# Latent cross-attention with heads in pairs, query weights in four buffers, and a last pair finished by batch

## The diff under test

Heads go in pairs. Unit n is now pair n // 4, batch n // 2 % 2 and head n % 2 of the pair, and two successive units of a batch are weighed together: `weigh(p, k)` puts head 0 on partitions 0 to 63 of `CT` and head 1 on 64 to 127, for half of the key groups at a time (k). So `Pt` exists twice, all four key quarters add up in the same place, and `ctxT`, `wlo`, `normalise` and `project` go by pair: 8 of each in place of 16. The value folds are four, of four heads each, all in stage c. Pool sends the sums of a pair in one transfer and brings them back in two, one for each half.

`front3` gives each batch's queries on one partition half only; ScalarE copies 128 columns, and VectorE's `cross` copies each half to the other. Fronts run two heads ahead (AHEAD), with four `Q`, two `qh` and `qr`, and head 1's front steps 1 and 2 before the first score. The `w128` buffers are four, and SP asks for stage e's weights only behind head 7's. In odd units VectorE copies groups 2 and 3 behind the maximum; ScalarE copies all others. Seven projections stand in the last four units and behind them; the last pair's sums are spread by TensorE (`spread_last`), and it is normalised and projected by batch. `wkv` is loaded once. Ten filler matmuls are added ahead of stage d's layer norm.

```diff
         def ln_tensor(n):
-            busy(bk[6], {1: 11, 4: 8, 5: 9}.get(n, 0))
+            busy(bk[6], {1: 11, 3: 10, 4: 8, 5: 9}.get(n, 0))
...
     def load(sp, w64):
         sp.dma_start(w64[:], a["d_w64"].rearrange("h p n -> p h n")).then_inc(w["w64_in"], 16)
-        for half in range(2):
-            sp.dma_start(wkv[:, :, half, :], a["d_wkv"]).then_inc(w["tail_in"], 16)
+        sp.dma_start(wkv[:], a["d_wkv"]).then_inc(w["tail_in"], 16)
...
         if k == 0:
-            nc.tensor.wait_ge(w["tail_in"], 48)
-        for hh in range(2):
-            h = 2 * k + hh
-            last = nc.tensor.matmul(FB[k][:, hh * D:(hh + 1) * D], wkv[:, h].rearrange("p t d -> p (t d)"), wo[:, h, :], start=True, stop=True)
+            nc.tensor.wait_ge(w["tail_in"], 32)
+        for pair in range(2):
+            for hh in range(2):
+                h = 4 * k + 2 * pair + hh
+                last = nc.tensor.matmul(FB[k][hh * LAT:(hh + 1) * LAT, pair * D:(pair + 1) * D], wkv[:, h, :], wo[:, h, :], start=True, stop=True)
...
+    KV = env["w_d"]["KV"]
+    w128 = env["w_d"]["w128"] + [sb(f"w128{x}", [P, DC * X_K + X_CQ]) for x in (2, 3)]
+    w_in = env["w_d"]["w_in"] + [sem(f"w_in{x}") for x in (2, 3)]
+    RING = len(w128)
...
+    def unit(n):
+
+        hp, b, x = n // (PAIR * B), n // PAIR % B, n % PAIR
+        return PAIR * hp + x, b
...
-        return {UNITS - 2: range(0, 6), UNITS - 1: range(6, 10)}.get(n, ())
+        return {UNITS - 4: (0, 1), UNITS - 3: (2, 3), UNITS - 2: (4,), UNITS - 1: (5,)}.get(n, ())
...
-            env["prefetch"](sp, "d")
             for h in range(2, X_H):
-                sp.wait_ge(f2_mm, h - 1)
-                sp.dma_start(w128[h % 2][:], a["d_w128"][h]).then_inc(w_in[h % 2], 16)
+                if h >= RING:
+                    sp.wait_ge(f2_mm, h - RING + 1)
+                sp.dma_start(w128[h % RING][:], a["d_w128"][h]).then_inc(w_in[h % RING], 16)
+                if h == 2 * RING - 1:
+                    env["prefetch"](sp, "d")
...
+            for hp in range(HP - 1):
+                x = hp % 2
+                pool.wait_ge(rc_done, PAIR * B * (hp + 1))
+                if hp >= 2:
+                    pool.wait_ge(rb_in, 16 * PAIR * (hp - 1))
+                pool.dma_start(spread[x].rearrange("h (q b) -> q h b", b=B), rc[x][:]).then_inc(rc_out, 16)
+                pool.wait_ge(rc_out, 16 * (hp + 1))
+                if hp >= 2:
+                    pool.wait_ge(ev_done, hp - 1)
+                for hh in range(PAIR):
+                    pool.dma_start(recb[x][SIDE[hh], :], spread[x, hh:hh + 1, :].to_broadcast([LAT, TOK])).then_inc(rb_in, 16)
...
             def front3(h):
+
                 pe.wait_ge(rope_done, h + 1)
                 for half in range(2):
-                    last = pe.matmul(FB[:, 0:TOK], wc[:, h, half, :], qr[:, half, :], start=(half == 0), stop=(half == 1))
+                    for b in range(B):
+                        last = pe.matmul(third(h)[SIDE[b], :], wc[:, h, half, :], qr[h % 2][:, half, b * P:(b + 1) * P],
+                                         start=(half == 0), stop=(half == 1))
...
-            def weigh(m):
-                h, b = m // 2, m % 2
-                if b == 0 and h:
-                    pe.wait_ge(ev_done, h)
+            def weigh(p, k):
+
+                hp, b = p // B, p % B
+                if b + k == 0 and hp:
+                    pe.wait_ge(ev_done, hp)
                 q = slice(b * P, (b + 1) * P)
-                for k in range(2):
-                    pe.wait_ge(pt_cp[0], 2 * m + k + 1)
-                    pe.wait_ge(pt_cp[1], 2 * m + k + 1)
+                done = 2 * (PAIR * p + 1) + k + 1
+                pe.wait_ge(pt_cp[0], done)
+                pe.wait_ge(pt_cp[1], done)
+                for g in (2 * k, 2 * k + 1):
                     for j in range(4):
-                        for half in range(2):
-                            last = pe.matmul(CT[half * LAT:(half + 1) * LAT, q], KV[:, b, 4 * k + j, half, :], Pt[2 * k + half][:, j, :],
-                                             start=(k + j == 0), stop=(k == 1 and j == 3))
-                            if b and k == 1 and j == 3:
-                                last.then_inc(pv_mm, 1)
-
-            def project(h):
-                if h == 0:
-                    pe.wait_ge(q_done, X_H)
-                pe.wait_ge(ev_done, h + 1)
+                        for x in range(PAIR):
+                            last = pe.matmul(context(p)[SIDE[x], q], KV[:, b, 4 * k + j, g % 2, :], Pt[x][g][:, j, :],
+                                             start=(g + j == 0), stop=(g == KG - 1 and j == 3))
+                if k and (b or hp == HP - 1):
+                    last.then_inc(pv_mm, 1)
+
...
+            def spread_last():
+
+                pe.wait_ge(rc_done, PAIR * B * HP)
                 for b in range(B):
+                    for x in range(PAIR):
+                        last = pe.matmul(bk[4][SIDE[x], b * P:(b + 1) * P], rc[(HP - 1) % 2][:, x, b:b + 1].to_broadcast([P, LAT]), ident,
+                                         start=True, stop=True)
+                last.then_inc(rl_mm, 1)
...
+            def project_last(b):
+                pe.wait_ge(ev_done, HP + b)
+                pe.matmul(bk[6 + b][:, 0:D], ctxT[:, HP - 1, b * P:(b + 1) * P], wlo[:, HP - 1, :], start=True, stop=True).then_inc(y_mm, 1)
...
-            early["values_tensor"](7)
+            front1(1)
+            front2(1)
             front3(0)
             for n in range(UNITS):
-                h, b = n // 2, n % 2
-                more = h + 1 < X_H
+                x, ahead = n % 2, n // 2 + AHEAD
+                more = ahead < X_H
                 if n:
                     turn(n - 1, 0)
                     turn(n - 1, 1)
                 score(n)
+                if n == 0:
+                    front3(1)
+                if x and n >= 3:
+                    weigh(n // 2 - 1, 1)
                 if n:
                     turn(n - 1, 2)
                     turn(n - 1, 3)
                 if more:
-                    (front3 if b else front1)(h + 1)
+                    (front3 if x else front1)(ahead)
                 for k in y_at(n):
                     project(k)
-                if n:
-                    weigh(n - 1)
-                if more and b == 0:
-                    front2(h + 1)
-            for k in range(10, X_H - 1):
-                project(k)
-            for g in range(KG):
-                turn(UNITS - 1, g)
-            weigh(UNITS - 1)
-            project(X_H - 1)
+                if x == 0 and n:
+                    weigh(n // 2 - 1, 0)
+                if more and x == 0:
+                    front2(ahead)
+            turn(UNITS - 1, 0)
+            turn(UNITS - 1, 1)
+            project(6)
+            weigh(UNITS // 2 - 1, 0)
+            turn(UNITS - 1, 2)
+            turn(UNITS - 1, 3)
+            spread_last()
+            weigh(UNITS // 2 - 1, 1)
+            project_last(0)
+            project_last(1)
 
...
                 if n:
-                    turn(n - 1, range(0 if b else 2, KG))
+                    turn(n - 1, range(2 if x else KG))
...
+                if x and ahead < X_H:
+                    front3(ahead)
+            turn(UNITS - 1, (1, 3))
+            act.wait_ge(ev_done, HP - 2)
+            act.wait_ge(rl_mm, 1)
+            act.copy(recb[(HP - 1) % 2][:], bk[4][:, 0:TOK]).then_inc(rl_cp, 1)
...
+            def cross(h):
+
+                dve.wait_ge(q_own, h + 1)
+                for b in range(B):
+                    last = dve.tensor_copy(Q[h % 4][SIDE[1 - b], 1, :], Q[h % 4][SIDE[b], 0, :])
+                last.then_inc(q_cross, 1)
...
             front1(0)
+            front1(1)
             rotate(0)
+            cross(0)
+            rotate(1)
             for n in range(UNITS):
-                h, b = n // 2, n % 2
-                if b and h + 1 < X_H:
-                    rotate(h + 1)
-                if b and h:
-                    normalise(h - 1)
-                if b == 0 and h:
-                    turn(n - 1)
+                x, ahead = n % 2, n // 2 + AHEAD
+                if x and ahead < X_H:
+                    rotate(ahead)
                 if n:
                     reciprocal(n - 1)
+                if x == 0 and n and n // 2 + 1 < X_H:
+                    cross(n // 2 + 1)
+                if n % 4 == 2 and n > 4:
+                    normalise(n // 4 - 1)
                 for k in range(2):
...
+                if n == 0:
+                    cross(1)
+                if x:
+                    turn(n - 1, (2, 3))
+                elif ahead < X_H:
+                    front1(ahead)
+            def normalise_last(b):
+                q = slice(b * P, (b + 1) * P)
+                dve.wait_ge(pv_mm, HP + b)
+                dve.wait_ge(rl_cp, 1)
```

(54 more changed lines are left out.)

125 lines of the change are left out of this document (49 added, 76 removed).

## The computation

```python
q_hk  = (hidden_q @ Wq.T).reshape(B, S, H, K)                 # K = 128
q_big = _apply_rope(einsum('bshk,hkq->bshq', q_hk, w_kc_q))   # 192
kv_r  = _apply_rope(kv_c)                                     # (B, 2048, 64)
q_r   = einsum('bshq,hqr->bhsr', q_big, W_qr)
k_r   = einsum('bld,hdr->bhlr', kv_r, W_kr)
attn  = softmax(einsum('bhsr,bhlr->bhsl', q_r, k_r), -1)
ctx_c = einsum('bhsl,bld->bhsd', attn, kv_r)                  # (.., 64)
ctx   = einsum('bhsd,hkd->bhsk', ctx_c, w_kc_kv)
x     = x + ctx.reshape(B, S, H * K) @ Wo.T
```

## Where the time went without the edit

| | us |
|---|---|
| median of 3 runs | 836.91 |
| lowest and highest | 836.86, 842.02 |
| the profiled execution's own time | 833.58 |
| its span | 831.8 |
| stage d in it, from about 419.6 | to 681.4 |
| TensorE busy | 728.2 (88%) |
| VectorE busy | 489.2 (59%) |
| ScalarE busy | 402.6 (48%) |

### Its profile

How to read it: one execution, slowest core, us unless ns; L and a number is a source line. 1 busy time by engine, 2 the same in 40 slices (tenths; PEclk the granted TensorE clock), 3 DMA queues, 4 the chain that set the end, 5 groups by cost and what they waited for, 6 DMA issues and landing times. The chain is left out here.

```text
span 831.8 us, 14813 instructions
## 1 busy us (share of the span) xinstructions
PE 728.2 (88%) x5523; PEld 564.2 (68%) x5524; DVE 489.2 (59%) x1171; ACT 402.6 (48%) x1097; POOL 162.6 (20%) x351
## 2 busy tenths in 40 slices
PE   5975657999999989795779999999999988987998
PEld 4864545888888877675546666776667776765655
DVE  1726665768878873633446666666666523884561
ACT  1605798567558555233645555555556422331320
POOL 1011454157547544000000000000000010000000
PEclk9767868999999999697699999999999999999999
DMA  5004312733133112007174121111100016000000
GB/s 207 1 1 168 119 32 65 255 112 109 29 97 112 24 47 63 2 26 156 46 255 79 19 36 19 25 30 19 36 19 14 8 41 270 1 1 0 1 0 13
DMA packets 44279, 53.23 MB, mean 64 GB/s; under 512 B 28880, under 2 KB 34256, under 8 KB 42960
## 3 DMA queue, kind: packets, MB, share of 16 engines
q1 hardware_dynamic: 42928, 50.16, 19.7%
q0 software_dynamic: 1280, 2.12, 2.4%
HBM read 50.90 MB, written 1.36 MB: 63 GB/s over the span
## 5 line engine op out<-in xcount | busy, mean ns | idle before, releaser
L1095 DVE SCALAR_TENSOR_TENSOR b_yc<-b_cpad,b_slab,b_yc 128x256 f32<-128x256 f32 x192 | 90.4, 542 | 18.7 <-ACT b_yc L949 18.5
L1714 ACT COPY d_Pt<-bank 128x512 f32<-128x512 f32 x96 | 51.6, 589 | 99.1 <-PE bank L1644 99.0
L1784 DVE TENSOR_REDUCE d_nm<-scores 128x1 f32<-128x1024 f32 x64 | 75.3, 1219 | 9.4 <-PE scores L1637 9.4
L1725 ACT ACTIVATE d_Pr<-scores,d_negm 128x1024 f32<-128x1024 f32 x64 | 70.7, 1109 | 17.7 <-DVE d_negm L1787 17.7
L1644 PEld LDWEIGHTS bank<-cst,d_Pr 128*128 128x128 f32 x512 | 56.1, 141 | 31.0 <-issue 24.7
L1644 PE MATMUL bank<-cst,d_Pr 128*128 128x128 f32 x512 | 69.2, 278 | 1.9 <-ACT d_Pr L1725 1.1
L700 PE MATMUL bank<-xnT,b_slab 128*128 128x256 f32 x256 | 63.7, 401 | 5.9 <-ACT b_cpad L940 5.9
L1637 PE MATMUL scores<-d_KM,d_Q 64*128 64x512 f32 x256 | 63.6, 615 | 3.9 <-ACT d_Q L1709 3.8
L1657 PE MATMUL bank<-d_Pt,d_KV 128*64 128x128 f32 x1024 | 63.0, 276 | 0.0
L1657 PEld LDWEIGHTS bank<-d_Pt,d_KV 128*64 128x64 f32 x1024 | 55.2, 137 | 10.4 <-issue 10.4
L700 PEld LDWEIGHTS bank<-xnT,b_slab 128*128 128x128 f32 x256 | 50.6, 203 | 14.1 <-issue 7.2
(11 more groups left out here) (339 smaller groups left out, 1515.3 us busy)
## 6 DMA issues: line engine op xcount, KB each, us to landing
b_slab<-in_b_slab SPq DMA_DIRECT2D x16, 520.0 KB, 3.5
b_wz<-in_b_wz SPq DMA_DIRECT2D x16, 256.0 KB, 3.3
b_wo<-in_b_wo SPq DMA_DIRECT2D x16, 256.0 KB, 2.9
d_w<-in_d_w SPq DMA_DIRECT2D x16, 224.0 KB, 2.7
b_DT<-b_cs SPq DMA_DIRECT2D x2, 1536.0 KB, 9.9
f_w<-in_f_w SPq DMA_DIRECT2D x3, 896.0 KB, 9.1
c_w<-in_c_w SPq DMA_DIRECT2D x2, 1024.0 KB, 6.1
d_wo<-in_d_wo SPq DMA_DIRECT2D x1, 2048.0 KB, 11.2
```

The lines of the kernel that those rows point to most:

```text
L1095: dve.scalar_tensor_tensor(yc[x][:, ch], src, tap, yc[x][:, ch], ALU.mult, ALU.add).then_inc(conv_step, 1)
L1714: act.copy(Pt[g][:].rearrange("p j q -> p (j q)"), TP[g % 2]).then_inc(pt_cp[g % 2], 1)
L1725: act.activation(Pr[b][:, keys], scores[:, 2 * k:2 * k + 2, :].rearrange("p g k -> p (g k)"), ACT.Exp, bias=negm[:, b:b + 1], accum_out=su ...
L1784: last = dve.tensor_reduce(nm2[:, b, k:k + 1], scores[:, 2 * k:2 * k + 2, :].rearrange("p g k -> p (g k)"), AX, ALU.max, negate=True)
```

## A guess before measuring

Cross-attention was taken as bound by TensorE; 446.0 + 13 x 14.06 + 7.6 + 7.6 + 6.65 + 14.87 put its end at 665.5, 15.9 less; 833.58 became 817.7, plus 3.3 for the median: 821.0, range 813.5 to 831.

## Measured

The kernel now needs 1.2% less time.

The median of four runs is 827.65 us (826.04 to 832.2) against 837.23 for the kernel before in the same comparison: ratio 0.9879, 95% interval 0.9846 to 0.9912, a gain of 1.2%. The forecast was 821.0, with a range of 813.5 to 831; the median lies 0.85 us inside the 828.5 up to which the prediction called a time faster. The profiled execution took 826.04, its span is 824.2 (before 831.8).

A forecast was written before the change was run, and what follows sets the result against it.

The forecast's parts named there:

- Slack 6.5, and 1.3 more in the even unit: 0: Transfers of a pair's sums: 8.4 us after its last reciprocal, needed 14.9 after that score, so no cost.
- rival one: Stage d's first pair: next stage's late loads meet its two transfers, 4 to 5 late once, 825.5; chance 0.11.
- the small end of the rival: Same meeting of loads and transfers, engines alternating between queues: each transfer 8 in place of 3.5, VectorE late by 1.2.
- by latency and no longer by TensorE: Odd unit: takes 6.45, since the second group's transposes wait for VectorE's copies behind the maximum, ending at 6.34.
- the term 2.2 for the two exponentials: Odd unit's path by maximum and exponential to the next score: 1.48 + 2.58 + 2.2 + 0.15 = 6.41.
- TensorE's own sum, 6.29: Odd unit's TensorE blocks: score 1.91, weigh 1.90, transposes 0.93, front three 0.62, transposes 0.93.
- Rival two, the draining: Front three: TensorE runs empty at both tiling-mode changes; 1.1 for front three, 0.34 more per head, 826; chance 0.09.
- what would prove me wrong: Signs: odd units at 7 or more, VectorE waiting for read-back beyond the first pair, clock below 1.00 in the start.
- Rivals three to five: Pool's transfers become the bound, slower (0.05); strips caused the earlier stage's wait, 818 (0.10); loop gains nothing, 828 (0.07).
- Pool's chain: Spread and read-back of pair sums become the bound, costing from over 14.8 us; 1% slower at 18.3, 845; chance 0.05.
- Strips: Stage before: strip loads of the compressed weights made it wait; without them 2.7 less, 818; chance 0.10.
- The loop: Two units 14.06 against 14.62, 0.56 less; against it, waits and latency eat the gain, 828, chance 0.07.

## Afterwards

### Why the prediction came out as it did

The time lies in the range, 6.65 above the forecast, and the mechanisms of the forecast are in the trace. In the profiled execution, the stage ended at 671.88 and not at 665.5: 6.4 more. That is 4.15 for the collision, 1.5 for the third score's clock, 0.07 x 13 = 0.9 for the odd units, and -0.2 for the last units and the tail. Stages e and f add 1.9: 8.3 in all. The profiled execution was 1.6 below the median, where I had added 3.3; that takes 1.7 back.

**Collision.** The step that failed is "Slack 6.5, and 1.3 more in the even unit: 0", for which I took the landing times of the earlier trace rows, where stage e's loads had landed (at 443.6) before the first spread was asked for (at 445.2). I held the case as rival one, with its place, and 4.5 as its price (4.15 measured), but gave it 0.11 on the ground that "the transfers are on another queue". That ground is wrong: another queue did not spare the 2 KB spread 10.6 us to landing. Three kernels that only move the loads show it.

That the price came so near is in part luck. I got 4.5 from a spread that lies behind all of the loads. It landed at 472.8, 8.3 ahead of the last of them (481.1), and the read-back beside the rest took 7.7. So both were slowed, as at the small end of the rival, but to 10.6 and 7.7 and not to 8 each; with the times measured from issue to use, that sum gives 0.65 + 10.86 + 8.36 - 14.9 - 1.3 = 3.7. The clock did the rest in part: behind the wait front two took 1.81 in place of 0.94. How the loads hold the small transfer up, in the DMA engines or in memory, no run here tells.

The rule of the Trainium skill (DMA: Bandwidth & Descriptors, Queues, rings and completion order), that an engine takes turns between queues by packets, had spoken for the small end. That the spread landed ahead of the last load agrees with it in kind. The 1.2 that I had worked out for that end does not hold; the measurement decides.

**Odd unit.** The forecast was 6.45, "by latency and no longer by TensorE", and it came out at 6.52, by latency. Both paths that I had laid out are there. The maximum began at 1.49 (1.48), and VectorE's copies ended at 5.80 (5.79). What I mis-sized is the term 2.2 for the two exponentials: with the read-out of the sums behind the second one it is 2.30 (533.99 to 536.29), and the path is 1.49 + 2.58 + 2.30 + 0.15 = 6.52 where I had 6.41. The path by VectorE's copies, which I had at 6.45, is the 6.50 of the kernel with the sums moved.

TensorE's own sum, 6.29, was too low as well; at some 6.45 it is still the smallest of the three. The transposes ahead of front three take 1.03 (533.73 to 534.76) and those behind it 1.09 (535.35 to 536.44), where I took 0.93 for each. Of the 1.09, 0.97 is what a block ahead of a score takes without column halves beside it (543.08 to 544.05), and some 0.07 is waiting. Front three is 0.59, so nearly my 0.62, and the weigh block is 1.89, as I said. Rival two, the draining, could thus be worth some 0.15 for each head, in the blocks beside front three and not in it, where I had put 0.5; no run sets it apart from other causes. The Trainium skill's rule (TensorEngine Tiling (Array Packing), Key Properties), that a change of tiling mode drains the engine, agrees in kind.

**Start.** The third score came at 446.01 and was forecast for 446.0. That is luck: the stage began 0.48 earlier than before, and from the first front to the third score it took 22.35 where the forecast has 21.86. Without the lower clock it would have been 0.9 earlier (21.4 with the fillers). I named the clock as what would prove me wrong, and put no price on it. The clock of 1.00 of the earlier trace rows did not carry over to a start with longer waits ahead of the scores.

**Tail.** 14.77 against 14.87. Done whole and by Pool it cost 2.66 there, by the wait for the read-back, and 6.4 in the stages behind, at a mean granted clock of 0.93 there in place of 0.97.

**Rivals three to five.** Pool's chain was not the bound but once, at the collision: 8 us for an ordinary pair, where 14.8 would decide. Strips: the wait of the stage before for the load ahead of them, in the kernel before and after, on TensorE:

```profile
389.07 2.82 PE L1497 MATMUL bank<-c_w 64*96 64x64 f32 x16 [6.87 <-DMA c_w<-in_d_w]
```
```profile
388.45 2.82 PE L1496 MATMUL bank<-c_w 64*96 64x64 f32 x16 [6.47 <-DMA c_w<-in_d_w]
```

In the twelve kernels without strips it is 6.11 to 6.87, so they gained 0.8 at most and not 2.7. The loop did gain, 0.49 for each pair of units.

**Stages behind.** I took them as unchanged. They lost 1.9 by lower clock stretches, at places where before also had one (0.91 in the window from 740 to 760). That idle stretches in front of them are the cause is shown by the fillers that removed them. That the change of stage d made them longer is not shown: the same code took from 150.8 to 154.3 there in the changed kernel and nine of the ten experiments that kept it, and 158.7 in the tenth, with its idle tail. This spread goes with the mean granted clock of the stretch: 0.99 in the three profiles of 150.4 to 150.9 (before is one), 0.97 in three of 152.3 to 152.6, 0.96 in five of 154.0 to 154.3, 0.93 in the one of 158.7.

### What to carry to other kernels

A rare load that is moved to where "both are needed much later" is not free: ask what small transfer, with an engine waiting for it, is in flight at the same time, and take the price from a row under load or assume the whole load in front of it. When two bounds of a loop are within some per cent, work out both with the neighbours that each block will have, since a block's cost depends on the one beside it (here 0.93 to 1.03 for the same transposes). A merged line can hide a wait inside a block; what an engine waits for is then read from what ends a fixed time before it starts, in every unit. Idle stretches of TensorE (here of 0.9 to 3.2 us) can cost twice, once as idle time and once by the clock of what follows, so a stage that begins or ends with waits is worth a look at the granted clock, and matmuls without a reader can hold it.

### What was unexpected of the hardware

A transfer of 2 KB on Pool's queue took 10.6 us to land beside ten loads on SP's queue, against 3.4 to 3.8 at the median of the same transfers in these kernels; in all eight kernels in which it starts amid these loads it is 10.3 to 11.9. Where the clock falls varies: with the odd units' maximum 0.2 us earlier the third score took 1.99 in place of 3.50, but the same code at the start, too, had its low clock from the first score through the second head's fronts in two profiles (the last pair by Pool, and the even units with more on VectorE: a first step of 10.57 us in place of 8.26).
